# Row maxima of all 16 heads beside the FFN, and another order in attention and normalisation

### What is the reference?

```python
h = _layernorm(x, axis=-1) * (1 + ca) + sa
x = x + ga * _L0_attn_ref(h, L0_attn_Wq, L0_attn_Wk, L0_attn_Wv, L0_attn_Wo, L0_attn_bo)
h = _layernorm(x, axis=-1) * (1 + cb) + sb
x = x + gb * _L0_ffn_ref(h, L0_ffn_w_gate, L0_ffn_w_up, L0_ffn_w_down)
...
scores = jnp.einsum('bhqd,bhkd->bhqk', q, k)
scores = jnp.where(causal[None, None], scores, NEG)
scores = scores + bias[None]
scores = scores / jnp.sqrt(jnp.float32(D))
w = jax.nn.softmax(scores, axis=-1)
ctx = jnp.einsum('bhqk,bhkd->bqhd', w, v).reshape(b, s, e)
return ctx @ Wo + bo
...
gated = jax.nn.silu(gate) * up
return jnp.einsum('bsh,dh->bsd', gated, w_down)
```

### What was edited?

All 64 units of a batch stand beside the FFN of the batch before: 48 spread over the 32 slots of the up products (one or two per slot), 16 after the first 16 of the 32 down products. One transpose of 128 columns turns all maxima, four down products later, and one set of three DMAs writes them. The attention stage has no units any more; its value products and transposes stand in other places between the score products. Batch 0 does its 64 units at the start, where the copies that stack its queries and keys are now issued ahead of the FFN weights, and units stand between the modulation products.

Normalisation and projection: the output projection signals each tile, the statistics of a tile follow its update, one residual moves behind the normalisation, the third bf16 parts of two projections wait for the normalisation, a small Silu activation stands ahead of the FFN, and the first FFN-up tile starts gate and up with the products of the high part. The rest of the diff renames, and gives modulation rows other PSUM banks.

```diff
+
+UP_UNITS = 48
+
+WO_BANK = (6, 7, 0, 1)
...
-        rowmax = ar(o, 64).rearrange("p (h t) -> p h t", h=H0); o += 64
+        rowmax = small[:, 0:P]
...
-            def max_rows(b, g):
-                sp.wait_ge(s["a_m4"], 2 * b + g + 1)
+            def max_rows(b):
+                sp.wait_ge(s["a_m4"], b + 1)
                 for a in range(3):
-                    sp.dma_start(qst[MAX_ROW + a:MAX_ROW + a + 1, HG * g:HG * g + HG, :],
-                                 mparts[0:32, g, a, :]).then_inc(s[f"a_mrow{g}"], 16)
+                    sp.dma_start(qst[MAX_ROW + a:MAX_ROW + a + 1, :, :],
+                                 mparts[0:NT * H0, 0, a, :]).then_inc(s["a_mrow0"], 16)
...
+            stack(0)
             sp.dma_start(wgate, chunks(wgate_d)).then_inc(s["in_ffn"], 16)
             sp.dma_start(wup, chunks(wup_d)).then_inc(s["in_ffn"], 16)
             sp.dma_start(wdown, chunks(wdown_d)).then_inc(s["in_ffn"], 16)
-            stack(0)
...
                         ln_pool(ln)
+                        pool.wait_ge(s["xhat_ready"], NT * (ln + 1))
                     pool.wait_ge(s["a_p2"], 4 * b + i + 1)
                     gp.tensor_tensor(parts[:, i, 2, :], resid[:, i, :], parts[:, i, 1, :], ALU.subtract)\
                         .then_inc(s["a_p3"], 1)
...
             with pool.Fori(0, B - 1) as b:
-                third_max_part(b, 1)
                 ln_pool(2 * b + 1)
+                residual_bias(b + 1, NT * (2 * b + 2))
                 third_parts(b + 1, 2 * b + 2)
-                residual_bias(b + 1, NT * (2 * b + 2))
-                third_max_part(b + 1, 0)
-            third_max_part(B - 1, 1)
+                third_max_part(b + 1)
...
-            def max_parts(b, g):
-                bank = (0, 7)[g]
-                act.wait_ge(s["a_mT"], 2 * b + g + 1)
-                ac.copy(mparts[0:32, g, 0, :], ps[0:32, bank, 0:P]).then_inc(s["a_m1"], 1)
-                act.wait_ge(s["a_m2"], 2 * b + g + 1)
-                ac.copy(mparts[0:32, g, 1, :], mres[0:32, g, :]).then_inc(s["a_m3"], 1)
+            def max_parts(b):
+                n = NT * H0
+                act.wait_ge(s["a_mT"], b + 1)
+                ac.copy(mparts[0:n, 0, 0, :], ps[0:n, 0, 0:P]).then_inc(s["a_m1"], 1)
+                act.wait_ge(s["a_m2"], b + 1)
+                ac.copy(mparts[0:n, 0, 1, :], mres[0:n, 0, :]).then_inc(s["a_m3"], 1)
 
...
-                    if h == HG:
-                        max_parts(b, 1)
...
                 if more:
                     qk_part(b + 1, 1, 1)
                     qk_part(b + 1, 2, 0)
+                    qk_part(b + 1, 2, 1)
                     qk_part(b + 1, 3, 0)
-                    qk_part(b + 1, 2, 1)
+
+            def b_all(b, more):
+
+                ac.activation(rsum1[:, 0, 0:1], scT[:, 0, 0, 0:1], ACT.Silu)
+                h_out(b, s["b_xT"], s["b_h"], 0, 6, 8, h0_hi, s["h_high"])
+                if more:
                     qk_part(b + 1, 3, 1)
-
-            def b_all(b):
-                h_out(b, s["b_xT"], s["b_h"], 0, 6, 8, h0_hi, s["h_high"])
                 ffn_act(b, 8, sgT, "b")
...
-                    v.reduce_max(rowmax[:, h:h + 1, qt], ps[:, banks_of[u % len(banks_of)], 0:(qt + 1) * P], AX_X)\
+                    h, qt = u // 4, QT_ORDER[u % 4]
+                    dve.wait_ge(s["a_s1"], 64 * b + u + 1)
+                    v.reduce_max(rowmax[:, NT * h + qt:NT * h + qt + 1], ps[:, banks_of[u % len(banks_of)], 0:(qt + 1) * P], AX_X)\
                         .then_inc(s["a_max"], 1)
...
-            def max_resid(b, g):
-                dve.wait_ge(s["a_m1"], 2 * b + g + 1)
-                v.tensor_tensor(mres[0:32, g, :], ps[0:32, (0, 7)[g], 0:P], mparts[0:32, g, 0, :], ALU.subtract)\
+            def max_resid(b):
+                n = NT * H0
+                dve.wait_ge(s["a_m1"], b + 1)
+                v.tensor_tensor(mres[0:n, 0, :], ps[0:n, 0, 0:P], mparts[0:n, 0, 0, :], ALU.subtract)\
                     .then_inc(s["a_m2"], 1)
...
             def a_core(b, more):
-                head_maxima(b, 1, (6, 7), 0, 32)
-                max_resid(b, 1)
-                if more:
-                    ln_stats(2 * b + 1, (b + 1) * NT)
                 for n in range(4):
                     if more and n == 2:
                         ln_apply(2 * b + 1, (b + 1) * NT)
                     dve.wait_ge(s["a_pv"], 4 * b + n + 1)
                     v.tensor_copy(oTs[:, n % 2, :], ps[:, 6, :]).then_inc(s["a_oT"], 1)
+                    if more and n == 0:
+                        ln_stats(2 * b + 1, (b + 1) * NT)
                     if more and n == 3:
                         resid_of(b + 1, 0)
                     dve.wait_ge(s["a_oTT"], 4 * b + n + 1)
...
+
+                def stats_of(t):
+                    dve.wait_ge(s["a_x"], 1 + NT * b + t + 1)
+                    ln_tiles(b * NT, t, t + 1)
+
+                gate = gates_bc[:, bass.ds(G0 + 2 * b, 1), :].rearrange("p a e -> p (a e)")
                 for t in range(NT):
-                    dve.wait_ge(s["a_o"], 2 * b + t // 2 + 1)
-                    x_update(b, NT * b + t, ps[:, t // 2, (t % 2) * E:(t % 2 + 1) * E], G0 + 2 * b,
-                             s["a_tmp"], s["a_x"], t % 2, NT * b + t)
-                dve.wait_ge(s["a_x"], 1 + NT * b + NT)
+                    dve.wait_ge(s["a_o"], NT * b + t + 1)
+                    v.scalar_tensor_tensor(out=utmp[:, t % 2, :], in0=ps[:, WO_BANK[t], 0:E], scalar=4.0, in1=gate,
+                                           op0=ALU.mult, op1=ALU.mult).then_inc(s["a_tmp"], 1)
+                    if t >= 1:
+                        stats_of(t - 1)
+                    dve.wait_ge(s["a_tmp"], NT * b + t + 1)
+                    xt = x_all[:, bass.ds((NT * b + t) * E, E)]
+                    v.tensor_tensor(xt, xt, utmp[:, t % 2, :], ALU.add).then_inc(s["a_x"], 1)
+                stats_of(NT - 1)
+                ln_moments(2 * b + 2 if more else 2 * B - 1)
...
+            head_maxima(0, (0, 1, 4, 5), 0, 24)
             for u in range(2):
                 gate_rows(u)
+            head_maxima(0, (0, 1, 4, 5), 24, 40)
             dve.wait_ge(s["modT_ps"], 3)
             mod_out(0, 6)
             mod_out(1, 0)
-            head_maxima(0, 0, (0, 1, 4, 5), 0, 32)
-            max_resid(0, 0)
+            head_maxima(0, (0, 1, 4, 5), 40, 4 * H0)
+            max_resid(0)
...
                 a_core(b, True)
-                ln_stats(2 * b + 2, b * NT)
                 resid_of(b + 1, 2)
-                resid_of(b + 1, 3)
                 dve.wait_ge(s["a_xT"], KE * (b + 1) + KE)
                 ln_apply(2 * b + 2, b * NT)
+                resid_of(b + 1, 3)
                 v_out(b + 1, 0)
                 v_out(b + 1, 1)
                 lower_part(s["b_h"], b, h0_hi, h0_lo)
-                ffn_dve(b, 8, gT, sgT, "b", G0 + 1, between=lambda u0, u1: head_maxima(b + 1, 0, (0, 1), u0, u1),
-                        after_up=lambda: max_resid(b + 1, 0))
+
+                def rest_of_maxima():
+                    head_maxima(b + 1, (0, 1), UP_UNITS, 4 * H0)
+                    max_resid(b + 1)
+
+                ffn_dve(b, 8, gT, sgT, "b", G0 + 1,
+                        between=lambda u0, u1: head_maxima(b + 1, (0, 1), u0 * UP_UNITS // 32, u1 * UP_UNITS // 32),
+                        after_up=rest_of_maxima)
             a_core(B - 1, False)
-            ln_stats(2 * B - 1, (B - 1) * NT)
             ln_apply(2 * B - 1, (B - 1) * NT)
             dve.wait_ge(s["b_x"], 1 + NT)
...
+                    if in_parts is not None and f == 0:
+
+                        for c in range(KE):
+                            pe.wait_ge(s["h_high"], KE * b + c + 1)
+                            for i, w in enumerate((gw, uw)):
+                                for a in w:
+                                    mm(ps[:, 2 + i, :], a[:, c, 0:P], in_parts[0][:, c, :],
+                                       start=(c == 0 and a is w[0]), stop=False)
+                        pe.wait_ge(s[k + "_h"], KE * b + KE)
+                        if between is not None:
+                            between(0)
+                            between(1)
+                        pe.wait_ge(s["h_low"], KE * b + KE)
...
+                            if in_parts is not None and f == 0 and m < 2 * KE:
+                                continue
                             last = mm(ps[:, 2 + i + 2 * (f % 3), :], a[:, c, f * P:(f + 1) * P], h[:, c, :],
                                       start=(m == 0), stop=(m == n - 1))
                             if m == n - 1:
                                 last.then_inc(s[k + done], 1)
-                            if between is not None and (m + 1) % (n // 2) == 0:
-                                between(4 * f + 2 * i + (m + 1) // (n // 2) - 1)
-
-            def ffn_down(b, nf, dw, gbuf, k, after_first=None):
+                            if between is not None and (m + 1) % (n // 2) == 0 and (f > 0 or m == n - 1):
```

(181 more changed lines are left out.)

8 lines of the change are left out of this document (3 added, 5 removed).

### Where does the old version spend its time?

The page is one execution under the profiler, slowest core; times in us unless marked ns, Lnnn a source line. Parts: engine busy times, 40 slices in busy tenths (PEclk is TensorE's granted clock), DMA queues, the critical chain, the costliest instruction groups (busy, mean ns, idle before and its releaser), DMA issues.

```text
span 1169.1 us, 16061 instructions
## 1 busy us (share of the span) xinstructions
PE 1030.4 (88%) x5675; PEld 725.5 (62%) x5676; DVE 589.3 (50%) x1261; ACT 373.8 (32%) x671; POOL 158.6 (14%) x146
## 2 busy tenths in 40 slices
PE   6679897989889986979999999999999999999990
PEld 4335574556455644857877787787778655666660
DVE  4563647454655443535746655574655453222234
ACT  2135214421532252335424542533453121111110
POOL 2040100110020000012003102200310005000015
PEclk9789899989998997989999999999999999999995
DMA  9731200110021003100000000000030652111104
GB/s 314 171 107 37 72 2 1 54 54 1 1 77 30 1 2 144 72 10 1 1 1 1 18 0 0 18 0 0 0 126 1 248 183 72 36 45 45 45 31 148
DMA packets 44968, 63.48 MB, mean 54 GB/s; under 512 B 7186, under 2 KB 37778, under 8 KB 44414
## 3 DMA queue, kind: packets, MB, share of 16 engines
q1 hardware_dynamic: 42292, 55.78, 15.2%
q0 software_dynamic: 2640, 7.21, 1.9%
HBM read 38.38 MB, written 11.82 MB: 43 GB/s over the span
## 4 chain that ended last, share of the span: by engine, by line
PE 68%; DVE 15%; ACT 7%; issue 7%; POOL 1%; DMA 1%; DVEq 0%; SPq 0%; POOLq 0%; ACTq 0%
PE ps L1219 13%; PE ps L1488 8%; PE ps L1232 7%; PE ps L1648 7%; PE ps L1561 5%; PE ps L1665 3%; PE ps L1553 3%; PE ps L1283 3%; PE ps L1302 3%; DVE arena L852 2%; ACT arena L665 2%; PE ps L1326 2%; DVE ssq L961 2%; DVE arena L970 2%; PE ps L1501 2%
## 5 line engine op out<-in xcount | busy, mean ns | idle before, releaser
L852 DVE TENSOR_REDUCE arena<-ps 128x1 f32<-128x512 f32 (+3 forms) x256 | 119.7, 488 | 63.3 <-PE ps L1285 57.3
L1488 PE MATMUL ps<-arena_parts,gates_bc_parts 128*128 128x512 f32 x384 | 109.8, 408 | 4.3 <-DVE arena L970 3.7
L565 ACT ACTIVATE arena<-ps 128x1280 f32<-128x1280 f32 x64 | 77.5, 1236 | 99.9 <-PE ps L1328 99.9
L1283 PE MATMUL ps<-arena 99*128 99x512 bf16 (+3 forms) x256 | 81.7, 327 | 20.6 <-DVE arena L852 10.0
L762 DVE SCALAR_TENSOR_TENSOR utmp<-ps,gates_bc 128x256 f32<-128x256 f32 x64 | 27.0, 421 | 133.4 <-PE ps L1561 72.2
L1219 PE MATMUL ps<-arena_parts,gates_bc_parts 128*128 128x512 f32 x256 | 89.6, 441 | 0.8 <-ACT arena_parts L522 0.7
L475 POOL TENSOR_TENSOR rnorm<-ssq,minus_half 128x8 f32<-128x8 f32 x32 | 52.7, 1648 | 241.1 <-DVE ssq L964 241.1
L1488 PEld LDWEIGHTS ps<-arena_parts,gates_bc_parts 128*128 128x128 f32 x384 | 69.5, 190 | 24.6 <-DVE arena L970 9.3
L1648 PE MATMUL ps<-arena,gates_bc 128*128 x184 | 82.9, 593 | 0.5 <-ACT gates_bc L711 0.5
L665 ACT ACTIVATE arena<-ps,nmax 128x192 f32<-128x192 f32 (+1 forms) x128 | 50.3, 404 | 93.7 <-DVE nmax L948 93.7
L1326 PE MATMUL ps<-arena 102*128 102x512 bf16 (+3 forms) x256 | 66.3, 305 | 8.0 <-DMA arena<-arena 5.2
(11 more groups left out here) (183 smaller groups left out, 1919.3 us busy)
## 6 DMA issues: line engine op xcount, KB each, us to landing
arena<-arena SPq DMA_DIRECT2D x96, 128.0 KB, 2.4
arena<-in_gu SPq DMA_DIRECT2D x8, 1024.0 KB, 14.3
WA<-in_dn SPq DMA_DIRECT2D x8, 512.0 KB, 12.4
routed_rows<-arena SPq DMA_DIRECT2D x23, 128.0 KB, 1.8
gates_bc<-routed_rows SPq DMA_DIRECT2D x23, 128.0 KB, 1.9
routed_out<-gates_bc POOLq DMA_DIRECT2D x23, 128.0 KB, 2.0
x_all<-in_x SPq DMA_DIRECT2D x4, 512.0 KB, 11.1
arena<-in_wkv SPq DMA_DIRECT2D x1, 2048.0 KB
```

Of the source, the lines that this page charges most:

```text
L565: ac.activation(probs[:, h % 8, :], banks(3 * (h % 2), 3)[:, 0:KM], ACT.Exp, scale=float(D0) ** -0.5).then_inc(s["a_exp"], 1)
L852: v.reduce_max(rowmax[:, h:h + 1, qt], ps[:, banks_of[u % len(banks_of)], 0:(qt + 1) * P], AX_X)\
L1283: mm(ps[:, bank, 0:(qt + 1) * P], qst[0:MAX_ROW, h, qt * P:(qt + 1) * P], kst[0:MAX_ROW, h, 0:(qt + 1) * P], start=True, stop=False)
L1488: last = mm(ps[:, bank + half, :], h[:, c, t * P:(t + 1) * P], w[:, c, col + half * 512:col + half * 512 + 512], start=(i == 0), stop=(i = ...
```

### How fast was the old version?

| | |
|---|---|
| median of three runs | 1170.73 us (1169.68 to 1172.21) |
| profiled execution, its own time | 1170.86 us |
| its span in the trace | 1169.1 us |
| TensorE busy | 1030.4 us (88%) |
| VectorE busy | 589.3 us (50%) |
| ScalarE busy | 373.8 us (32%) |
| row-maximum reductions (VectorE, 256) | 119.7 us, 488 ns each |

### What was predicted before the run?

It took VectorE's row-maximum reductions to bound the first half of attention and TensorE to bound FFN-up. Attention -48, FFN units +26, waits +6, start +5 and normalisation -8 gave -19 us: 1152 us, range 1137 to 1166.

### Did it help?

New time over old: 0.9608, so faster.

The kernel after the change takes 1124.80 us (median of four runs, 1123.31 to 1126.91), the kernel before 1170.77 us beside it. The ratio is 0.9608 with a 95% interval of 0.9589 to 0.9627: faster by 3.9%, or 46.0 us. The forecast was 1152 us with a range of 1137 to 1166.

The account below looks back on a forecast made before the run.

Parts of the forecast that it names:

- -11 for the units: Attention, FFN and start: -48 for units leaving, +26 for units added, +6 for waits, +5 at the start, in us.
- -8 for the order of normalisation: Normalisation: the finer order, with statistics between the updates, may return 2 us per batch, 8 in all.
- The attention stage: Attention without its 32 units per batch: about 29 us instead of 40.9, 12 us less per batch, 48 in all.
- The price of the units in the FFN: 32 more units in three FFNs, 8.7 us each, 26 in all; bank and VectorE waits 2 per batch, 6 in all.
- the feared way to a slower kernel: VectorE sets FFN-up, 8 us per FFN beyond the sum; start's 12.82 us wholly added: about 1184 us; slower, chance 0.11.
- The start: Kernel start: 32 more reductions cost as much as the first 12.82 us, but earlier copies cut this to 5.
- The tail: Stage between attention and FFN: only the finer order of normalisation was priced, 2 us saved per batch, 8 in all.

### Why was the prediction wrong?

**The main cause.** The kernel is 46.0 us faster for three reasons, of which the prediction priced only the first. The row-maximum units moved alone make it 1152.8 us, 17.9 us less. Keeping GpSimd idle while VectorE normalises, done alone in the kernel before, makes it 1151.3 us, 19.4 us less; taking this out of the kernel after costs 16.8 us. The order of the first FFN-up tile, taken out of the kernel after, costs 7.9 us. These three come to 42.6 to 45.2 us; what is left, 1 to 3 us, was not measured by itself: it is the statistics between the updates, the early Silu and errors of the sums.

The forecast of -19 us was -11 for the units and -8 for the order of normalisation. Measured were -17.9 with the units alone, and -28.0 from there to the kernel after, of which GpSimd's order is 16.8 to 19.4 and the first tile 7.9. The term of 8 us is the one that failed.

**The attention stage: right.** The prediction took 12 us off each of four stages, by adding up what sixteen heads and four value products cost once the row-maximum units are gone. The stage fell from 40.9 to 27.9 us, 13.0 per batch. TensorE is busy for 26.1 of the 27.9 us and ScalarE for 20.1.

**The price of the units in the FFN: near, and somewhat too high.** It took 8.7 us for 32 more units, 0.27 us each, and 2 us of waits; the 8.7 came from two stretches at clocks of 0.92 and 0.90. With the old first tile and a clock of 1.00, FFN-up takes 35.8 us with 48 units and 32.6 with 32, so 16 units cost 3.2 us, 0.2 each. FFN-down grew by 4.6 us for its 16, among them 0.35 us of waiting for the DMA of the maxima. That is 7.8 us per batch where 10.7 were forecast. VectorE, busy for 26.7 of 35.1 us in the kernel after, held TensorE up for 0.6 us there, so the feared way to a slower kernel, VectorE setting FFN-up, did not come about.

**The start: too cheap.** It took 5 us for 32 more units at the start, because the copies of queries and keys are issued earlier. The transpose of the maxima came at 66.85 us instead of 57.10, so the cost was 9.75. The first reductions do start eleven microseconds earlier, at 33.17 instead of 44.22 us. But units now stand between modulation products, and VectorE's other work between the reductions: from 32 to 67 us VectorE is busy for 28.6 of 35.0 us, and the mean clock is 0.70.

**The tail: the step that failed.** The prediction read the change of the normalisation as finer statistics worth 2 us per batch, 8 in all. It gave no price to two lines of the diff, the wait of GpSimd for the normalisation and the residual bias moved ahead, and so put at nothing both what GpSimd costs VectorE and what VectorE's delay costs TensorE. In the kernel before, VectorE's four passes took 5.08 us beside GpSimd operations of 2.38 us (two third parts) and 2.38 us (the residual bias); with GpSimd idle the same passes take 1.38 us. In the kernel before with only those two lines changed, the tail fell from 22.6 to 18.5 us, 12.4 us in three batches. The tail of the kernel after is 15.3 us shorter in four batches, so at most about 2.9 us are left for the finer statistics and the rest, where 8 were forecast. The row was there to be read: 5.08 us for four passes that took 1.37 us each time the same line ran earlier in the batch.

The Trainium skill, "SBUF — State Buffer", section "Terms", says that VectorE and GpSimd arbitrate for a pair of SBUF ports, which one of them holds for a full instruction while the other is blocked. The trace agrees in kind: the second pass ends 0.15 us behind the end of a GpSimd operation, and GpSimd's operations hardly lengthen (1.20 us for a third part beside the passes, 1.16 away from them). That the ports are the cause, rather than something else the two share, no run here shows.

**The clock: not in the sum at all.** The prediction took FFN-up of before, 33.00 us at a clock of 0.92, as TensorE at its limit. It was not: the window from the first FFN product shows 35.0 us at 0.90, and at 1.00 the same work took 32.6. While VectorE was held up, TensorE idled for 4.1 us, and the granted clock behind that wait was 0.50, the 1.2 GHz level, also in the first FFN-up tile. Filling the wait with 16 products in three batches, and leaving it as long, made the kernel 9.1 us faster. With the units moved alone the clock still fell, to a mean of 0.91 in FFN-up, so the units did not mend it.

The wait is not the whole account. In the one profiled execution of each kernel, with the wait filled the clock was 1.00 in one of the three FFN-ups with units and 0.95 in two; with the wait shortened by GpSimd's order alone it was 1.00 in two and 0.90 in one; with the first tile put back in the kernel after it was 1.00 in two and 0.95 in one. Only the kernel after, with the wait short and the first tile filled, shows 1.00 in all three. What brings the clock down where no long wait precedes is not shown.

The Trainium skill, "TensorE: Matmul & The Clock Gate", section "HAM oscillation — how this bites in real kernels", describes the pattern of the long wait: a wait between groups of products brings the clock down, and the next group starts cold. The trace agrees for the wait of 4.1 us, with 0.50 behind it; the dips behind a filled or short wait are not explained by it.

**The first FFN-up tile: not in the sum.** The prediction gave it no price. Products that need only the high part now fill the wait for the full and the low part. With the old order put back alone the kernel took 1132.7 us, 7.9 us more. At full clock the new order gave 0.7 us in one FFN-up, and 2.4 and 2.2 us where the old order also ran at a lower clock.

**The sum.** Forecast -48 + 26 + 6 + 5 - 8 = -19. Measured in the two profiles up to the start of the second layer: attention -51.1, FFN +11.4 (with the clock and the first tile in it), start +10.3, tail -15.3, together -44.7. The start is good to about 2 us: the unchanged start code put the first score product at 60.6 to 62.6 us in three profiles. Attention was 3 off and the start 5. The tail missed by 7.3, with the wrong cause besides. The FFN missed by 20.6: the units cost 7.8 us per batch and not 10.7 (8.7 in three batches), and the rest, by subtraction 11.9, is put down to the clock and the first tile. That the forecast of 1152 us is what the units alone gave is partly luck: it has 8 us for a normalisation that this kernel does not have.

### What carries over to other kernels?

When the same instruction on the same shape takes three times as long in one place as in another, look at what the neighbouring engine runs at that moment before pricing the stage. Read the clock column of a stage before calling it bound by TensorE: a stage at 0.90 can hold time that a shorter or filled wait ahead of it gives back, here 2.4 us of 35.0. Price every line of a diff that moves a wait between engines, also one that looks like tidying.

### What was not expected of the hardware?

- Four VectorE passes of 128x256 took 5.08 us with GpSimd busy beside them and 1.38 us without; GpSimd's operations were hardly slower for it (1.20 us against 1.16 for a third part).
- A TensorE wait of 4.1 us was followed by a clock of 0.50 that reached into the next stage and cost 2.4 us there; 16 products without use in that wait, in three batches, made the kernel 9.1 us faster.
- The clock also fell without a long wait: 0.74 over the first 6.5 us of an FFN-up behind the filled wait, with TensorE busy for 5.56 of them.
